# Quantising pieces, weight subtractions and the last tile's products in another order, in a two-layer transformer kernel on eight cores

### Which function is being tuned?

```python
x = x + _L0_attn_ref(_layernorm(x), Wq, Wk, Wv, Wo)          # 16 heads of 16, full attention over 1024 rows
x = x + _L0_ffn_ref(_layernorm(x), w1, w2, w3)               # ternary weights, 256 -> 704 -> 256
x = x + _L1_attn_ref(_layernorm(x), wq, wk, wv, wo)          # 32 heads of 64, causal window of 32
x = x + _L1_ffn_ref(_layernorm(x), w1, b1, w2, b2)           # ternary weights, 256 -> 1024 -> 256

def absmean_quant(w):                                        # second feed-forward part
    scale = jnp.mean(jnp.abs(w))
    mask = (jnp.abs(w) >= scale * 0.7).astype(w.dtype)
    return jnp.sign(w) * mask

h = jnp.einsum('bsd,fd->bsf', x, w1_q) + b1
h = jax.nn.gelu(h, approximate=False)
out = jnp.einsum('bsf,df->bsd', h, w2_q) + b2
```

### What was edited?

On VectorE the eight quantising pieces move later by one place or more; pieces 6 and 7 now stand after the last `turn_back`. The wait for all pieces in `up1` becomes a wait for the first four, and `down1` waits for the rest. On GpSimd `weight_low` 2 goes ahead of the powers, and `weight_low` 3 ahead of the next powers. In the last part TensorE does six products of zeros before it turns tile 1, does three `up1` of tile 1, and from there takes `up1` of tile 1 in turn with `down1` of tile 0; VectorE makes the low half of tile 1 after the sixth split of tile 0 and not after the eighth. No other operation is added or left out.

```diff
@@ -917,7 +917,7 @@
                 if f == 0:
                     e.wait_ge(lo2_done, 2 + t + 1)
                 if n == 0:
-                    e.wait_ge(u_done, U_PIECES)
+                    e.wait_ge(u_done, U_PIECES // 2)
                     e.wait_ge(pj_read, NPJ)
                     e.wait_ge(tr_moved, NPJ)
                 if n >= len(UP1_BANKS):
@@ -928,15 +928,18 @@
                                   start=(k == 0 and part == 0), stop=(k == KC - 1 and part == 1))
                 last.then_inc(up_ready, 1)
 
-            def down1(t):
+            def down1(t, first=0, end=NF1):
                 a, b = columns(1, t)
-                e.wait_ge(sT_done, NU)
-                for f in range(NF1):
+                if first == 0:
+                    e.wait_ge(sT_done, NU)
+                    e.wait_ge(u_done, U_PIECES)
+                for f in range(first, end):
                     e.wait_ge(hlo_done, up_index(1, t, f) + 1)
                     for part, hs in enumerate((hhi, hlo)):
                         last = MM(bank(4 + t)[:, 0:DM], hs[:, f, a:b], u2[:, f, :],
                                   start=(f == 0 and part == 0), stop=(f == NF1 - 1 and part == 1))
-                last.then_inc(down_ready, 1)
+                if end == NF1:
+                    last.then_inc(down_ready, 1)
 
 
 
@@ -1123,10 +1126,14 @@
             out1(7)
             for n in range(3, 8):
                 up1(0, n)
+            keep_warm(6, 6)
             turn1(1)
-            down1(0)
-            for n in range(8):
+            for n in range(3):
                 up1(1, n)
+            down1(0, 0, 3)
+            for n in range(3, 8):
+                up1(1, n)
+                down1(0, n, n + 1)
             down1(1)
 
         @block.scalar
@@ -1658,8 +1665,6 @@
                 empty(n)
             empty(37)
             empty(38)
-            ternary(0)
-            ternary(1)
             after_out0(0)
             after_out0(2)
             empty(39)
@@ -1669,35 +1674,34 @@
             empty(41)
             split_low(e, 0, 0)
             empty(42)
+            ternary(0)
             hidden(0, 0)
             for n in range(1, 3):
                 hidden(0, n)
                 empty(n + 43)
             hidden(0, 3)
-            ternary(2)
+            ternary(1)
             for n in range(4, 6):
                 empty(n + 42)
                 hidden(0, n)
             empty(48)
-            ternary(3)
+            ternary(2)
             after_down0(0)
             ln_norm(e, 2, 0)
             after_down0(1)
-            ternary(4)
+            ternary(3)
             move_low(0)
             ln_norm(e, 2, 2)
-            ternary(5)
+            ternary(4)
             empty(50)
             move_low(2)
 
             rope(0)
-            ternary(6)
             empty(51)
             rope(1)
             after_out0(1)
             rope(2)
             ln_norm(e, 1, 1)
-            ternary(7)
             split_low(e, 0, 1)
             rope(3)
             hidden(1, 0)
@@ -1708,6 +1712,7 @@
             for n in range(4):
                 split_hidden(e, 0, 1, n)
             hidden(1, 4)
+            ternary(5)
             hidden(1, 5)
             split_hidden(e, 0, 1, 4)
             split_hidden(e, 0, 1, 5)
@@ -1747,15 +1752,18 @@
             split_low(e, 1, 0)
             denominators(7)
             turn_back(7)
+            ternary(6)
             for n in range(3):
                 split_hidden(e, 1, 0, n)
+            ternary(7)
             after_out1(1)
             split_hidden(e, 1, 0, 3)
             split_hidden(e, 1, 0, 4)
             ln_norm(e, 3, 1)
-            for n in range(5, 8):
+            split_hidden(e, 1, 0, 5)
+            split_low(e, 1, 1)
+            for n in range(6, 8):
                 split_hidden(e, 1, 0, n)
-            split_low(e, 1, 1)
             for n in range(8):
                 split_hidden(e, 1, 1, n)
             after_down1(0)
@@ -1837,14 +1845,14 @@
             weight_low(e, 1)
             ternary(2)
             ternary(3)
+            weight_low(e, 2)
             ln_pow(e, 1, 0)
             ln_pow(e, 1, 2)
-            weight_low(e, 2)
             for n in range(6):
                 split_hidden(e, 0, 0, n)
+            weight_low(e, 3)
             ln_pow(e, 2, 0)
             ln_pow(e, 2, 2)
-            weight_low(e, 3)
 
             rotate(0)
             weight_low(e, 4)
```

### What does the profiler show before the change?

How to read it: one execution, slowest core, us unless ns; L and a number is a source line. 1 busy time by engine, 2 the same in 40 slices (tenths; PEclk the granted TensorE clock), 3 DMA queues, 4 the chain that set the end, 5 groups by cost and what they waited for, 6 DMA issues and landing times.

```text
span 202.7 us, 4487 instructions; the slowest of 8 cores (200.9 to 202.7 us)
## 1 busy us (share of the span) xinstructions
PE 178.0 (88%) x1672; PEld 105.8 (52%) x1672; DVE 164.5 (81%) x352; ACT 102.2 (50%) x236; POOL 107.7 (53%) x105
## 2 busy tenths in 40 slices
PE   7398787999999999759999699599899987999794
PEld 2155752444454544325556355266554766888571
DVE  6567979978796964995787999987999999894675
ACT  2035799779988772615764633232423241525540
POOL 5253620089999999550452638750647665533110
PEclk9958999999999999976999999969999999999999
DMA  4649999997000000000000000220000120000001
GB/s 108 202 122 252 299 289 325 333 276 222 3 0 3 2 0 3 0 0 3 0 3 0 2 3 0 45 51 13 13 3 0 34 49 13 3 0 3 0 0 52
DMA packets 13684, 13.83 MB, mean 68 GB/s; under 512 B 5632, under 2 KB 12000, under 8 KB 13408
## 3 DMA queue, kind: packets, MB, share of 16 engines
q1 hardware_dynamic: 12960, 13.03, 23.1%
q10 hardware_dynamic: 704, 0.52, 1.2%
HBM read 12.24 MB, written 0.26 MB: 62 GB/s over the span
## 4 chain that ended last, share of the span: by engine, by line
PE 37%; DVE 30%; issue 8%; ACT 5%; POOL 4%; ACTq 0%; DVEq 0%; POOLq 0%
PE psum L723 7%; PE psum L710 6%; PE psum L670 5%; PE psum L755 4%; DVE xn L359 3%; PE psum L904 3%; ACT area L1212 3%; PE psum L788 2%; DVE mneg L1415 2%; DVE area L1543 2%; DVE area L1565 2%; DVE area L1563 2%; DVE mneg L1486 2%; PE psum L729 2%; DVE area L1538 2%
## 5 line engine op out<-in xcount | busy, mean ns | idle before, releaser
L1212 ACT ACTIVATE area<-psum 128x320 f32<-128x320 f32 (+1 forms) x96 | 42.2, 496 | 18.2 <-PE psum L710 16.6
L1486 DVE TENSOR_REDUCE mneg<-psum 128x1 f16<-128x1024 f32 x31 | 37.1, 1221 | 10.4 <-PE psum L670 10.4
L710 PE MATMUL psum<-area 128*128 128x320 f16 (+1 forms) x96 | 28.7, 338 | 1.1 <-ACT area L1212 0.7
L723 PE MATMUL psum<-area 128*32 128x160 f32 (+1 forms) x512 | 23.2, 301 | 0.3 <-DVE thr L1428 0.3
L670 PE MATMUL psum<-area 128*128 128x512 f16 x62 | 19.0, 388 | 2.5 <-DVE mneg L1486 2.3
L1822 POOL TENSOR_TENSOR area<-area 128x512 f32<-128x512 f32 (+1 forms) x11 | 14.3, 1300 | 9.1 <-DVE area L1543 9.1
L723 PEld LDWEIGHTS psum<-area 128*32 128x32 f32 x512 | 13.1, 112 | 10.0 <-issue 6.5
L710 PEld LDWEIGHTS psum<-area 128*128 128x128 f16 x96 | 9.1, 98 | 16.9 <-ACT area L1212 9.3
L1805 POOL TENSOR_SCALAR t<-area,thr 128x1408 f16<-128x1408 f32 (+2 forms) x4 | 12.1, 3032 | 9.6 <-DVE thr L1428 9.5
L348 POOL TENSOR_SCALAR rstd<-mv 128x1 f32<-128x1 f32 (+2 forms) x12 | 2.8, 234 | 26.5 <-DVE mv L341 26.5
L904 PE MATMUL psum<-wo_s,area 128*128 128x256 f32 x64 | 15.1, 381 | 0.2 <-ACT area L1257 0.2
(11 more groups left out here) (142 smaller groups left out, 418.0 us busy)
## 6 DMA issues: line engine op xcount, KB each, us to landing
area<-f1w SPq DMA_DIRECT2D x2, 1024.0 KB, 15.0
wq_s<-wq SPq DMA_DIRECT2D x1, 2048.0 KB, 12.8
wo_s<-wo SPq DMA_DIRECT2D x1, 2048.0 KB, 18.9
area<-w SPq DMA_DIRECT2D x2, 704.0 KB, 8.0
area<-x_in SPq DMA_DIRECT2D x4, 256.0 KB, 7.4
area<-vals SPq DMA_DIRECT2D x32, 32.0 KB, 1.9
area<-w SPq DMA_DIRECT2D x1, 640.0 KB, 10.7
wk_s<-wk SPq DMA_DIRECT2D x1, 512.0 KB, 8.4
```

The costliest lines, as they stand in the source:

```text
L710: MM(bank(score_bank(step, part))[:, 0:heads * group_size(step)], KT[:, j, kt * P:(kt + 1) * P], q, start=True, stop=True).then_inc(st_rea ...
L723: last = MM(psum[QD * h:QD * h + QD, 7, 0:n], V0[:, kt, GJ[r][1], :], prob0[:, step % PR, h * n:(h + 1) * n], start=(kt == 0), stop=(kt == ...
L1212: act.activation(prob0[:, step % PR, part * n:(part + 1) * n], bank(score_bank(step, part))[:, 0:n], ACT.Exp, scale=float(D0) ** -0.5).the ...
L1486: dve.tensor_reduce(mneg[:, which:which + 1], psum[:, b:b + 2, :], AX.XY, ALU.max, negate=True).then_inc(max_done, 1)
```

### What were the times without the change?

| what | us |
|---|---|
| median of 3 runs | 204.9 (203.73 to 211.28) |
| the profiled execution, its own time | 204.5 |
| its span, slowest core | 202.7 |
| busy: TensorE | 178.0 (88%) |
| busy: VectorE | 164.5 (81%) |
| busy: ScalarE | 102.2 (50%) |
| busy: GpSimd | 107.7 (53%) |

### What was expected?

Between 80 and 132 us one path was taken to bound: VectorE's statistics and norms, then TensorE waiting and running at half clock. 204.9 - 1.9 - 1.6 - 2.6 - 0.4 = 198.4, 199.2 us with small losses, range 196.3 to 202.6.

### Faster or slower?

The kernel now needs 3.9% less time.

The changed kernel took 196.5 us (median of 4 runs), and the ratio of its runs to those of the kernel before is 0.9612 (95% interval 0.9532 to 0.9692): 7.9 us off 204.9. In one of the four runs, and in half of those of the kernel before, a die ran in a slower state; the ratio leaves these out. The profiled execution took 196.84 us with a span of 195.0 us on its slowest core; TensorE's busy time fell from 178.0 to 172.9 us though it has six products more, and its mean granted clock rose from 0.958 to 0.982 on the slowest core.

What follows compares the result with a forecast made beforehand.

Steps and rivals of the forecast that it cites:

- First stretch, norms 1.9 us sooner: End of the first attention: with pieces moved behind, the two norms end when GpSimd's powers allow, about 1.9 us sooner.
- First stretch, clock 1.6 of a possible 2.5 us: After the norms: TensorE's wait shrinks; if its clock no longer falls to 0.50, up to 2.5 us return, 1.6 counted.
- Second stretch, 2.6 us: Second group's up products: the last piece leaves, TensorE gains 2.2 us and some clock, VectorE repays 1.25 us; 2.6 counted.
- Last part, 0.4 us net: After the second attention: last tile's low half skips two splits, 0.9 us; two pieces delay the last statistics some 0.5.
- The loss of 0.8 us set aside "for small losses": Whole kernel: unspecified small losses, taking the forecast from 198.4 to 199.2 us.
- The feared collision: Near 107 us: the weight subtraction moved up stretches a VectorE quantising piece by 1.7 us ahead of the next statistics.
- The strongest way to the other side: Subtraction stretches a piece by 1.7 us and the clock still falls in both places: some 202.5 us; within 2% given 0.25.

### Why was the forecast right in direction and short in size?

The forecast was 199.2 us (196.3 to 202.6), a gain of 5.7 us; the measured gain is 7.9 us by the ratio, and the time of 196.5 us lies just inside the lower end of the range. Parts are compared at landmarks: the start of an operation in the slowest, profiled core, less that of one row maximum near 80 us, up to which all the programs are the same. By them the gain is 8.1 us, 2.4 more than forecast: 1.0 from the norms, 0.4 from the clock in the first stretch, 1.6 from the losses set aside, less 0.6 from the other two terms. The forecast's first stretch is the end of the first attention, up to the first down products (the last products of the first feed-forward part); its second stretch lies around the up products of the second group; its last part follows the second attention.

**The main cause** of the gain is that quantising pieces, VectorE work that nothing near them needs, no longer stand ahead of layer-norm work that TensorE waits for, so that TensorE waits less and keeps its full clock. Half clock by itself was worth some 3.5 us of the 8.1: with nothing but products of zeros put into TensorE's waits, the kernel before kept its clock at 1.00, started the second attention 3.5 us sooner and took 201.2 us against 204.05.

Put back in the first stretch alone (two pieces ahead of the first residual, GpSimd's subtraction behind the powers) the kernel took 201.57 us, and its last residual came 4.84 us later than in the changed kernel. With the two pieces alone put back it took 202.3 us. With one piece alone put back ahead of the second group's low half it took 198.35 us, and the last residual came 2.02 us later: 1.1 us of it is the wait, since six of the eight cores kept their clock and came only that much later, and the rest is half clock on the two that did not. With GpSimd's whole order put back it took 197.45 us, 0.44 us later by the trace, and with the last part in its old order 197.12 us, 0.47 us later. The run of the first stretch as a whole, the one piece, GpSimd's order and the last part sum to 7.77 of the 8.12 us between the traces of before and after; about 0.1 us of that is counted twice, since the first and the third both put one GpSimd subtraction back. The rest, some 0.4 us, no run puts back. It may lie in a piece that stood near 120 us before, whose second operation took 1.63 us instead of 0.75, and that now stands later.

- **First stretch, norms 1.9 us sooner: the term was too small.** The forecast said that the two norms, freed of the pieces ahead of them, end as soon as GpSimd's powers allow. They do; they ended 2.86 us sooner. The step that failed is that GpSimd's powers "end as late as before": they ended 0.7 us sooner (6.18 us after the row maximum against 6.91), and 0.6 of that is that GpSimd's own small quantising operations, no longer beside VectorE's pieces, were shorter. The timeline of GpSimd before and after shows it, and with the two pieces put back they took 1.16 and 0.98 us again:

```profile
80.92 1.17 POOL L1807 TENSOR_SCALAR work<-area,thr 64x256 f16<-64x256 f32 x1
82.18 0.98 POOL L1809 TENSOR_TENSOR t<-t,work 64x256 f16<-64x256 f16 x1
```

```profile
81.37 0.92 POOL L1815 TENSOR_SCALAR work<-area,thr 64x256 f16<-64x256 f32 x1
82.37 0.66 POOL L1817 TENSOR_TENSOR t<-t,work 64x256 f16<-64x256 f16 x1
83.00 2.13 POOL L532 TENSOR_TENSOR wq_s<-wv_s,wq_s 128x1024 f16<-128x1024 f32 x1
```

Had the powers ended as late as before, a norm of 0.4 us behind them would still have been over 2.1 us sooner than before, so 0.2 us is the forecast's own sizing. The norms' stretching (2.47 us for a pair that needs 0.8) was no cause of its own: with GpSimd's old order they were stretched to 2.48 us again and ended only 0.09 us later, because the powers, with no subtraction ahead of them, ended 2.1 us sooner (4.13 against 6.18). An order with this subtraction neither ahead of the powers nor beside the norms was not tried.

- **First stretch, clock 1.6 of a possible 2.5 us: counted in part where the fall went whole.** It was not taken as sure that the fall to 0.50 would go. It went: from the norms to the first down products it was 17.10 us before and 15.07 changed, 2.03 us less. That this is the clock, and not a change of order, the kernel before shows with nothing but zero products put into TensorE's waits: VectorE as late as ever, the clock at 1.00, and the down products 2.4 us sooner. The changed kernel gets 0.4 us less here than the zeros brought; in it TensorE waits 1.0 us for VectorE just ahead of the down products, in a stretch that has taken up two quantising pieces. The page "TensorE: Matmul & The Clock Gate" of the Trainium skill (section "What's actually happening") says that activity releases the throttle, and gives its two levels as 1.2 and 2.4 GHz. The trace agrees: the granted clock was 0.50 or 1.00 of full speed in these stretches, and products of zeros in the waits kept it at 1.00.

- **Second stretch, 2.6 us: right in mechanism, somewhat too much.** The low half no longer waits for a piece, TensorE's wait of 2.27 us and the half clock after it are gone, and a piece of 1.25 us is paid later by VectorE. From the turn ahead of the second group to the second attention the gain is 2.28 us (5.69 to 7.97), and one piece put back costs 2.02 us.

- **Last part, 0.4 us net: 0.16 us, a term too large.** The forecast had 0.9 us from the new order and 0.5 us lost to the two pieces put there. Between the kernel before, the changed one and the one with the old order put back, the order brings 0.5 us and the pieces take 0.3. Part of what VectorE gains is lost because the last residual now waits 0.53 us for TensorE's last products.

- **The loss of 0.8 us set aside "for small losses": a gain instead.** From the first down products to the turn ahead of the second group, the changed kernel gained 0.8 us more (4.89 to 5.69). This is the largest part of what the forecast missed. The feared collision came: the comparison near 103 us was stretched from 0.48 to 2.13 us by the subtraction moved beside it. But the 32-row norm near 110 us was no longer stretched (0.40 us, 2.21 before), and GpSimd's new order as a whole was 0.44 us better than the old one, not worse. What makes up the other half of the 0.8 us no run shows.

The strongest way to the other side had this collision right, with its 1.7 us, and the clock wrong: in the profiled execution of the changed kernel the clock was at 1.00 on all eight cores from 20 to 190 us.

### What carries over to other kernels?

Work that fills gaps of a full engine is paid by its place, not by its length: a piece of 1.25 us cost 2 us ahead of an operand that TensorE waited for, and two such pieces cost 0.3 us in the last part, where VectorE had waits. Where TensorE's wait is followed by half clock, count the clock's loss with the wait, and look at all cores: the slowest one sets the time, and the clock may fall on that one and not on its neighbours; zero products in the wait are the cheap test of how much it is, and sometimes the cheap cure. Before an elementwise operation of one engine is moved, look at what the other engine's timeline does at the new place.

### What did the runs show of the hardware that was not expected?

- VectorE operations beside a GpSimd subtraction of 128x1024 were not slowed by one factor; they lasted until shortly after its end. In the kernel before the 32-row norm took 2.21 us instead of 0.40 and ended 0.14 us after the subtraction:

```profile
113.50 2.12 POOL L532 TENSOR_TENSOR wv_s<-wq_s,wv_s 128x1024 f16<-128x1024 f32 x1
```

```profile
113.55 2.21 DVE L359 TENSOR_SCALAR xn<-x,mv,rstd 32x256 f32<-32x256 f32 x1
```

The same comparison, 0.48 us by itself, took 2.13 us in the changed kernel and 2.87 us with the two pieces put back, as it started earlier or later against the subtraction; both times it ended 0.28 us after it. Statistics and row maxima were not lengthened: in the changed kernel the statistics at 83.25 us took 0.41 us and the row maximum at 83.80 us 1.18 us beside the subtraction of 83.00 to 85.13 us. The page "GPSIMD Engine Reference" of the Trainium skill (section "Key points") names as touched VectorE's 2-port modes and operations with two SBUF inputs; the trace agrees, since the second operation of a piece, with two SBUF inputs, took 2.49 us instead of 0.75.
- It works in the other direction too, and less: GpSimd's 64x256 operations took 1.17 and 0.98 us beside VectorE's quantising pieces, and 0.92 and 0.66 us without.
- The same wait brought half clock on some cores and not on others. With one piece put back, all eight cores of the profiled execution had the wait of 2.23 us, after a stretch in which TensorE was never idle. Two of them fell to 0.50 (1.2 GHz), six stayed at 1.00, and the two had their last residual 0.9 to 1.1 us later than the six. In the kernel before all eight fell in both places, at the first place with waits of 2.29 and 1.04 us close together and at the second with one of 2.27 us.
